# Inverting attention's sums of exponentials on ScalarE (exp of minus log) instead of VectorE

## The diff under test

VectorE's reciprocal of the sums goes. ScalarE takes their logarithm and then the exponential of its negative, both in place, with a semaphore between. It does so for group c-1 after the exponentials of group c and before the queries of group c+4 and the context of group c are copied, and for the last group at the end of the stage. In the first stage that is after the first Gelus. Ahead of the second attention the table set that holds both functions is loaded explicitly.

```diff
@@ semaphores
-        s_den, s_rden = sem("s_den"), sem("s_rden")
+        s_den, s_lnden, s_rden = sem("s_den"), sem("s_lnden"), sem("s_rden")
@@ ScalarE, attention
+                def divide_one(c):
+
+                    act.wait_ge(s_den, c + 1)
+                    act.activation(den[:, c % 2, :], den[:, c % 2, :], ACT.Ln).then_inc(s_lnden, 1)
+                    act.wait_ge(s_lnden, c + 1)
+                    act.activation(den[:, c % 2, :], den[:, c % 2, :], ACT.Exp, scale=-1.0).then_inc(s_rden, 1)
+
...
                 for c in range(first, end):
                     exponentials(c)
+                    if c > first:
+                        divide_one(c - 1)
                     if c == end - 2:
                         early()
...
                     if st == 1 and c - first in V_TURN:
                         values(V_TURN[c - first])
+                divide_one(end - 1)
...
                 mlp_gelu(1 + e)
+            act.preload_act_table_set("natural_log_exp_and_others")
             evac_T(4, parts=range(2))
             attention(1, lambda: evac_T(5, parts=range(2)), lambda: None)
@@ VectorE, divisor(c)
                     dve.stream_shuffle(den[:, c % 2, :], ctxu[:, c % 2, :], [HD] * 32).then_inc(s_den, 1)
-                    dve.wait_ge(s_den, c + 1)
-                    dve.reciprocal(den[:, c % 2, :], den[:, c % 2, :]).then_inc(s_rden, 1)
```

## The program it belongs to

```python
scores = jnp.einsum('bqhd,bkhd->bhqk', q, k) / jnp.sqrt(jnp.float32(D))
attn = jax.nn.softmax(scores, axis=-1)
ctx = jnp.einsum('bhqk,bkhd->bqhd', attn, v).reshape(B, N, E)
x = x + ctx @ out_w.T + out_b
```

## Baseline

| what | value |
|---|---|
| median of 3 runs | 712.09 us (708.04 to 712.6) |
| profiled execution, its own time | 707.77 us |
| span of the profile, mean granted clock | 706.0 us, 0.956 |
| busy over the span | TensorE 606.7, VectorE 425.9, ScalarE 264.9, GpSimd 222.4 us |
| first attention | about 271 to 357 us: TensorE busy 73.7, VectorE 59.9, ScalarE 38.4 us of 86 |
| second attention | about 540 to 626 us: TensorE busy 68.1, VectorE 66.0, ScalarE 37.2 us of 86 |
| reciprocal | 24 of 1753 ns, 42.1 us in all |
| maximum | 24 of 2.24 to 2.29 us, 54.1 us in all |
| other work on ScalarE in a group | exponentials 2 of 1021 ns (1.94 us together), queries with bias 0.47 us, context copy 0.37 us |
| turned scores of a group, TensorE | 1.15 us |

### One profiled run, no edit

The page is one execution under the profiler, slowest core; times in us unless marked ns, Lnnn a source line. Parts: engine busy times, 40 slices in busy tenths (PEclk is TensorE's granted clock), DMA queues, the critical chain, the costliest instruction groups (busy, mean ns, idle before and its releaser), DMA issues.

```text
span 706.0 us, 9545 instructions
## 1 busy us (share of the span) xinstructions
PE 606.7 (86%) x3485; PEld 378.4 (54%) x3486; DVE 425.9 (60%) x639; ACT 264.9 (38%) x426; POOL 222.4 (32%) x176
## 2 busy tenths in 40 slices
PE   5976986978988787988889989999998798679996
PEld 2351322322322275565547657676677466478995
DVE  5558998998999876877622511110025878753463
ACT  3575655646633224444432241212123543420110
POOL 2105886986976633011100000000000011114254
PEclk9995998998999999999999999999999999997998
DMA  6020020020020000231049501010000000002453
GB/s 196 0 61 8 12 56 0 12 57 4 11 53 0 0 1 14 83 109 45 1 116 306 210 1 67 1 67 1 1 0 9 11 13 12 1 1 90 126 160 102
DMA packets 21000, 35.66 MB, mean 51 GB/s; under 512 B 5736, under 2 KB 15486, under 8 KB 20654
## 3 DMA queue, kind: packets, MB, share of 16 engines
q1 hardware_dynamic: 19342, 31.26, 15.2%
q0 software_dynamic: 1616, 3.84, 1.5%
HBM read 25.08 MB, written 8.37 MB: 47 GB/s over the span
## 4 chain that ended last, share of the span: by engine, by line
PE 55%; DVE 20%; issue 16%; ACT 5%; POOL 3%; DMA 1%; DVEq 0%; ACTq 0%; POOLq 0%
PE ps L1520 11%; PE ps L1501 7%; DVE nmx L953 7%; PE ps L1206 5%; DVE ps L883 5%; PE ps L1504 4%; PE ps L1444 3%; PE ps L1663 2%; PE ps L1302 2%; PE ps L1682 2%; POOL hC L476 2%; PE ps L1408 1%; PE ps L1378 1%; PE ps L1257 1%; PE ps L1400 1%
## 5 line engine op out<-in xcount | busy, mean ns | idle before, releaser
L476 POOL TENSOR_TENSOR hC<-hst,Crep 128x1024 f32<-128x1024 f32 x48 | 113.4, 2363 | 70.3 <-DVE hst L886 66.5
L886 DVE TENSOR_TENSOR_SCAN hst<-dA,ps 128x1024 f32<-128x1024 f32 x48 | 109.8, 2287 | 14.8 <-ACT dA L637 10.5
L1302 PE MATMUL ps<-hC,gsum 128*96 128x512 f32 x192 | 102.5, 618 | 3.1 <-POOL hC L476 3.1
L463 POOL TENSOR_TENSOR rstd<-vare,neghalf 128x2 f32<-128x2 f32 (+1 forms) x24 | 18.9, 787 | 218.1 <-DVE vare L805 218.1
L637 ACT ACTIVATE dA<-ps,negA 128x510 f32<-128x510 f32 x96 | 65.7, 684 | 56.2 <-PE ps L1282 39.6
L691 ACT ACTIVATE hid<-ps,hb 128x512 f32<-128x512 f32 x60 | 36.7, 686 | 104.4 <-PE ps L1504 104.4
L1066 DVE SCALAR_TENSOR_TENSOR xres<-ps,comb,xres 128x192 f32<-128x192 f32 x32 | 11.9, 413 | 95.5 <-PE ps L1520 95.5
L725 ACT ACTIVATE pT<-ps 128x1024 f32<-128x1024 f32 x48 | 46.5, 1021 | 49.2 <-PE ps L1423 49.2
L1520 PEld LDWEIGHTS ps<-ew,hid 128*128 128x128 f32 x384 | 62.3, 190 | 3.1 <-ACT hid L691 2.3
L1520 PE MATMUL ps<-ew,hid 128*128 128x192 f32 x384 | 63.8, 327 | 0.0
L883 DVE TENSOR_TENSOR ps<-ps,Brep 128x1024 f32<-128x1024 f32 x48 | 58.1, 1210 | 3.7 <-PE ps L1295 3.6
(11 more groups left out here) (229 smaller groups left out, 936.4 us busy)
## 6 DMA issues: line engine op xcount, KB each, us to landing
fw<-in_fw SPq DMA_DIRECT2D x2, 2688.0 KB, 19.3
ew<-in_ew SPq DMA_DIRECT2D x8, 576.0 KB, 3.9
sorted_rows<-in_blank_rows SPq DMA_DIRECT2D x1, 4427.5 KB, 35.9
d_stk<-d_parts SPq DMA_DIRECT2D x36, 64.0 KB, 2.0
u_stk<-u_parts SPq DMA_DIRECT2D x36, 64.0 KB, 2.0
xr<-sorted_rows SPq DMA_DIRECT2D x23, 96.5 KB, 2.0
xs<-sorted_rows SPq DMA_DIRECT2D x23, 96.0 KB, 2.1
kT<-qkT SPq DMA_DIRECT2D x88, 16.0 KB, 1.8
```

The costliest lines, as they stand in the source:

```text
L476: pool.tensor_tensor(in_scan_order(hC[:, i % NH], k), as_scanned(hst[:, i % NH], k), as_scanned(Crep[:, k % 2], k), ALU.mult).then_inc(s_h ...
L886: dve.tensor_tensor_scan(hst[:, i % NH], dA[:, i % 2].rearrange("p b t -> p (b t)"), pair, 0.0, ALU.mult, ALU.add).then_inc(s_scan, 1)
L1302: pe.matmul(ps[0:DI, hf, :], gsum[:, i % NG, :], hC[:, i % NH, hf * HALF:(hf + 1) * HALF], start=False, stop=(i == NBLK - 1), skip_group_c ...
```

## Timing with the edit

The edit saved 1.5% of the run time.

The changed kernel took 699.16 us (median of 4 runs, 697.89 to 702.35) against 710.07 us before (4 runs, 707.87 to 712.6): ratio 0.9848, 95% interval 0.9825 to 0.9871, 1.5% faster. The range of 697 to 709 us held it; the point forecast, 703 us, was 3.8 us too high. TensorE's mean granted clock was 0.958 in the changed kernel's three shortest runs (697.89 to 699.64 us). Of the kernel before, which ran again beside the experiments, two runs at 0.959 and 0.960 took 707.29 and 705.89 us, and twelve at 0.949 to 0.953 took 709.37 to 714.04 us. At like clocks the difference is therefore 6 to 9 us; whether the kernel before brings on the lower clock is open.

The account below looks back on a forecast made before the run. VectorE was taken to pace both attention stages before the change, with ScalarE's lengthened loop limiting ordinary groups after it. Gains 4.5 + 9 less 2 and 2.5 made 9 us, so 703 us, range 697 to 709.

Parts of the forecast that it names:

- 42 us left VectorE and 10.9 came out of the kernel: Ordinary group of four heads: the 1.75 us leaving VectorE is worth only about 0.5 us before TensorE's scores bind.
- ScalarE's longer loop as the next bound: Both attentions: with 0.95 us more the ScalarE loop takes 5.1 us against 5.24, so an ordinary group gains about 0.15 us.
- First attention, 4.5 us forecast: First stage: four ordinary groups gain 0.15 us each, six with projection or value work about 0.65 each; 4.5 us.
- Second attention, 9 us forecast with its end: Second stage: three image groups at 1.75 us, two with normalisation at 1.2, the rest 0.15, 0.7 at its end; 9 us.
- Three image groups: Second attention, groups where VectorE also adds an image and takes statistics: all 1.75 us counts in each.
- the two groups with the normalisation: Second attention: two groups with the normalisation were to gain 1.2 us each.
- The seam at the end of the first attention: Last division after Gelu: table loads make it 2.3 to 3.6 us, not 1.75, and hold up Gelu; 2 us lost.
- The explicit load ahead of the second attention: Second attention's start: the table load moves off the first exponentials and gives almost nothing.
- the ScalarE term: 2.5 us more taken off the gain for groups where the lengthened ScalarE loop binds.

## Looking back

### Why the prediction was right, and where its terms were off

**Main cause.** In each group of four heads VectorE's queue held the 1.75 us reciprocal between the shuffle and the next maximum, and that maximum began when the reciprocal ended and not when TensorE's scores were there: 0.58 us after them in an ordinary group, 1.8 us where VectorE also added an image and took statistics. Without the reciprocal it begins 0.06 us after the scores. First to last maximum fell from 68.6 to 61.7 us in the first attention and from 67.8 to 61.7 us in the second. That the reciprocal's place in VectorE's queue did it is shown by a kernel that moved nothing to ScalarE and only took the reciprocal over half of its columns (0.95 us): its maximum already waited 0.21 us for the scores in an ordinary group, and it took 697.97 us, ratio 0.9813 (0.9778 to 0.9849), against 699.16 us, 0.9848 (0.9825 to 0.9871), for the change.

**42 us left VectorE and 10.9 came out of the kernel: foreseen, and shown.** The prediction said that in an ordinary group moving the reciprocal is worth only about 0.5 us before TensorE's scores bind. It read that rightly (the 0.08 us by which its end of the reciprocal, 300.62, lies behind the maximum's start, 300.54, is an overlap of two neighbours in the trace); the ordinary groups of the first attention then gave 0.25 to 0.43 us where no low clock fell in. The maxima's idle time for scores went from 8.3 to 27.5 us. With the maximum halved on top of the change (another 1.07 us off VectorE in each group), nine of eleven groups gave at most 0.14 us. After the change VectorE no longer binds. In groups with projection or value work it is TensorE's own order that does, with one wait of 0.28 us for the first exponential; an ordinary group has 4.86 us of TensorE work that overlaps by 0.35 us, and 0.5 us of waits for ScalarE's first exponential and context copy. Whether a faster exponential would shorten it was not tried.

**ScalarE's longer loop as the next bound: wrong, and this is the step that failed.** The prediction put 0.95 us of logarithm and exponential into a loop of 5.1 us, so that an ordinary group would gain only 0.15 us, and took off 2.5 us more for groups where that loop binds. The two operations took 0.88 us together, so their size was right. The loop did not bind: ordinary groups went from 5.24 to 4.81 and 4.99 us, and with the division left out altogether every distance between maxima of the first attention stayed within 0.01 us (61.68 against 61.67 us in all), and nine of eleven in the second, the other two at TensorE's lower clock. With the inversion done twice over, 0.9 us more, two ordinary groups grew by about 0.55 us and groups with projection or values by nothing: ScalarE had about 0.3 us of room in the one kind and over 0.9 us in the other. The mistake was in the sum. Exponentials, inversion, queries and context copy were added end to end to 3.73 us, and 1.15 us of turned scores and 0.2 us of hand-overs made it 5.1. In the trace the four took 3.65 us (300.32 to 303.97), of which 0.22 us was the copy waiting for TensorE's values, so ScalarE's own part was 3.43 us, 0.3 us less than summed, and with the same two terms on top the loop is 4.8 us, under the 4.81 and 4.99 us that the ordinary groups took. What the copy waited for last was TensorE's queries and keys and values behind the first exponential, a path that the prediction did not add up. The 2.5 us were never lost.

**First attention, 4.5 us forecast, 6.9 in the trace: close for the change's own part, by two errors that offset each other, with a clock share that was not forecast.** In two of its groups (6.19 and 6.36 us before) TensorE's granted clock stood at 0.50, its lower level of 1.2 GHz, for some three microseconds each; against the 5.24 us of an ordinary group that is 2.1 us, an estimate. Without it the attention gave 4.8 us. Five groups with other TensorE work gave 0.58 to 0.66 us each, 3.0 us, where six at 0.65 were forecast; the ordinary ones gave the other 1.8 us, where 0.6 was forecast, because ScalarE did not bind.

**Second attention, 9 us forecast with its end, 6.9 measured: two terms mis-sized.** Three image groups were counted at 1.75 us each. Only two have a maximum behind them, and gave 1.75 and 1.67 us; the third comes after the last maximum. Of the two groups with the normalisation, counted at 1.2 us each, one gave 0.99 us (5.83 to 4.84) and the other nothing (6.03 and 6.10), since TensorE's value products already set its period. Four other groups, counted at 0.15 us each, gave 0.33 to 0.66 us, 1.8 us in all. Its end gave 0.77 us of 0.7 forecast.

**The seam at the end of the first attention, 2 us forecast, 1.2 measured.** The direction and the table loads were right: two loads of 1.28 us ahead of the division and one after it for Gelu. From the shuffle's start to GpSimd's product 2.30 us became 3.49. The held-up Gelus showed no cost of their own in these two traces: from the last projection's start to the second attention the traces have 180.71 us before and 180.72 after. The Trainium skill, "ScalarE: Activation LUTs", section "What ACT_TABLE_LOAD costs", gives 1283 ns for the load and about 1380 ns of drain for a switch, 2.66 us. The trace agrees on the load and not on the switch: from the start of the logarithm's load at 352.86 to the start of the next one at 354.59 there are 1.73 us with a 0.42 us activation in it, so a switch cost 1.3 us here, and the measurement decides. The explicit load ahead of the second attention gave nothing there, as forecast: its first two distances stayed 6.10 and 4.59 us.

**What the terms make.** 4.8 + 6.1 + 0.8 - 1.2 = 10.5 us, worked out from the traces, beside 9 us forecast. The forecast lost 2.5 us to the ScalarE term and 0.8 us to the seam, and its over-count in the second attention (2.1 us) hid most of that, so that the sum came this close is partly luck. The spans differ by 9.9 us, as they also hold 2.1 us of low clock in the first attention that went, 0.8 us at the end, and 3.4 us lost ahead of the first attention. The medians differ by 10.9 us (710.07 to 699.16); the forecast started from 712.09, so 2.0 of its 3.8 us of error come from where it started. At like mean clocks (0.958 to 0.960) the kernel before took 705.89 and 707.29 us and the changed one 697.89 to 699.64, which is 6 to 9 us; the rest of the 10.9 us goes with a lower clock in most runs of the kernel before.

**What stays open.** Low-clock stretches of TensorE moved between the kernels, and with them two to five microseconds. In two kernels with the whole reciprocal on VectorE in the first attention its third and eleventh distances ran slow, and the start-to-first-maximum stretch, whose instructions are the same in all kernels, took 271.6 and 272.0 us; with the reciprocal halved it took 271.7 us. In the five with the reciprocal gone from there the slow groups were absent and that earlier stretch took 273.0 to 275.6 us. In two of those five the second attention had two slow groups instead (63.1 and 63.0 us in place of 61.7). One profile of each cannot say whether these go together. For the same reason the shares of the attentions are known from the traces only. The change in the second attention alone took 700.16 us, ratio 0.9865 (0.9806 to 0.9923), an interval that holds both the 7 us its trace shows and the full change's 0.9848. So the medians show only about 1 us for the first attention's share, and the two spans 2.6 us, less than the 4.8 - 1.2 us of its own stretches because of the slower start: whether the change brings that start with it is open, and if it does, the first attention's part is worth less than the sum above says. A kernel with the division left out, 3 us shorter at the seam in its trace, took 700.23 us.

### What to carry to other kernels

Ask what the work behind an instruction in its engine's queue waits for, and measure from the end of that input to its start: that distance, not the instruction's length, is the most that moving it can give. Here it was 0.58 of 1.75 us in an ordinary group, which in the first attention then gave 0.25 to 0.43 us; all of the 1.75 us came out only where VectorE's queue held other work too. When work moves to another engine, don't add that engine's durations end to end into a loop: look whether its last operation waits for its queue or for another engine's result, which is its slack. And put a move of functions to ScalarE on a table-set map first: inside one set the pair cost 0.88 us, behind a Gelu 3.4 us plus a reload.

### What the runs showed of the hardware that was not expected

- The table was loaded twice for a logarithm directly followed by an exponential (at 352.86 and 354.59 us), although one set holds both and was loaded by hand elsewhere in the same kernel, where 23 such pairs ran with no load between. The Trainium skill, "ScalarE: Activation LUTs", section "Table sets: the hidden batching unit", has one load for a logarithm and then an exponential; the trace agrees only where the kernel loads that set explicitly, and has two where its source asks for none.
- The same maximum took 2.23 us when it followed the reciprocal at once and 2.29 us when it had waited for the scores (mean 2254 ns before, 2293 ns after). Nothing here shows the same of other instructions.
- A reciprocal of 256 elements a partition took 1753 ns on VectorE and of 128 elements 0.95 us, while ScalarE did logarithm and exponential of 256 in 416 ns each: two passes there cost half of one here.
- TensorE's granted clock fell to 0.50, its lower level of 1.2 GHz, for some three microseconds at a time inside the attentions (0.50 from 282 to 285 us in the kernel before), in places that differed between kernels with mean clocks of 0.949 to 0.959. Before that fall TensorE had been busy 0.50, 0.00 and 0.44 us in the three microseconds from 278 to 281 us. In the changed kernel it was busy 0.00, 0.44 and 0.47 us from 282 to 285 us and the clock stayed at 1.00, so such a pause is not enough to forecast the fall. Each costs about as much as the smaller terms of a forecast like this one.
